# An eight-stage transformer kernel on one core: head 0 of the second attention loaded during the projection, fillers on TensorE, normalisations in halves

### What is the reference?

```python
x = x + L0_attn(h)   # h = layernorm(x) in every line; 16 heads of 64, windows of 128 and 32 global tokens
x = x + h + gate * (softmax over the best 8 of 512 keys) @ values   # h = layernorm(x)
# L1_attn: 16 heads of 8, all 2048 tokens attend to all 2048
q = rope(h @ Wq.T + bq);  k = rope(h @ Wk.T + bk);  v = h @ Wv.T + bv
x = x + softmax(q @ k.T / sqrt(8)) @ v @ Wo.T + bo
x = x + alpha * mlp(h) + (1 - alpha) * (the two best of 8 expert mlps)(h)
```

### Which lines change?

- **`ln_block`**: statistics, aggregation, root, inverse and normalisation are done for tiles 0 to 7 and for tiles 8 to 15, in the order that the diff shows. TensorE runs 17 fp32 matmuls of 128 columns whose result is not used: 11 wait for steps 2, 4, ... 22 of VectorE's statistics, and 6 follow.
- **`project1_block`**: jobs 0 to 3 are now k, 4 to 7 are q. After each store but the first SP waits for the store before it and issues two transfers of 32 KB, head 0's quarter of that job (`load_first`). v is copied by ScalarE without its bias. The block no longer waits for the stores.
- **`attn1_block`**: SP waits for the last stores, loads the last quarter of head 0's q and then heads 1 and 2 as before. TensorE's `rows` wait for all of head 0's k and for the quarter of q that they read. After each of the 64 matmuls of head 0's maxima stands a matmul of a tile of ones, of the same shape, in the other 64 partitions and in another bank; the same after each of the 12 of head 1. `turn_max(0)` moves from before matmul 4 to before matmul 8 of these. The four fp32 matmuls go. GpSimd adds v's bias as it fills `vx`.
- `memory_block`: GpSimd fills the tile of ones, at the end of its program.

```diff
--- before.py
+++ after.py
-            for t in range(NT):
-                nc.vector.bn_stats(m.stats[:, t * 6:t * 6 + 6], m.x[:, t * D:(t + 1) * D]).then_inc(variance_steps, 1)
-
...
+            def stats(half):
+                for t in range(half * HALF, (half + 1) * HALF):
+                    nc.vector.bn_stats(m.stats[:, t * 6:t * 6 + 6], m.x[:, t * D:(t + 1) * D]).then_inc(variance_steps, 1)
+
+            def variances(half, steps):
+                own = slice(half * HALF, (half + 1) * HALF)
+                dve.wait_ge(variance_steps, steps)
+                for t in range(half * HALF, (half + 1) * HALF):
+                    nc.vector.bn_aggr(m.moments[:, t * 2:t * 2 + 2], m.stats[:, t * 6:t * 6 + 6]).then_inc(variance_steps, 1)
+                dve.wait_ge(variance_steps, steps + HALF)
+                nc.vector.tensor_scalar(m.rstd[:, own], mv[:, own, 1], EPS, None, ALU.add).then_inc(variance_steps, 1)
+
+            def invert(half):
+                own = slice(half * HALF, (half + 1) * HALF)
+                dve.wait_ge(std_ready, half + 1)
+                nc.vector.reciprocal(m.rstd[:, own], m.std[:, own]).then_inc(rstd_ready, 1)
+            def normalise(half):
+                dve.wait_ge(rstd_ready, half + 1)
+                for t in range(half * HALF, (half + 1) * HALF):
+                    if t % TPB != POOL_TILE:
+                        nc.vector.tensor_scalar(m.xn[:, t * D:(t + 1) * D], m.x[:, t * D:(t + 1) * D],
+                                                mv[:, t, 0:1], m.rstd[:, t:t + 1], ALU.subtract, ALU.mult).then_inc(xn_ready, 1)
+
+            stats(0)
+            variances(0, HALF)
+            stats(1)
+            invert(0)
+            variances(1, 3 * HALF + 1)
+            normalise(0)
+            invert(1)
+            normalise(1)
...
-            pool.wait_ge(rstd_ready, 1)
             for t in range(POOL_TILE, NT, TPB):
+                pool.wait_ge(rstd_ready, t // HALF + 1)
...
-            act.wait_ge(variance_steps, 2 * NT + 1)
-            nc.scalar.activation(m.std[:, :], m.rstd[:, :], ACT.Sqrt).then_inc(std_ready, 1)
+            for half in range(2):
+                own = slice(half * HALF, (half + 1) * HALF)
+                act.wait_ge(variance_steps, (2 * HALF + 1, 4 * HALF + 2)[half])
+                nc.scalar.activation(m.std[:, own], m.rstd[:, own], ACT.Sqrt).then_inc(std_ready, 1)
             for c in range(NC):
...
+            def keep_clock():
+
+                nc.tensor.matmul(m.psum[:, NC, 0:P], m.ident[:, :], m.ones[:, :], start=True, stop=True)
+
+            for step in range(2, 3 * HALF, 2):
+                pe.wait_ge(variance_steps, step)
+                keep_clock()
+            for _ in range(FILLERS):
+                keep_clock()
...
+            pool.wait_ge(sums_filled, 1)
+            nc.gpsimd.memset(m.fill[:, :].bitcast(F32), 1.0).then_inc(sums_filled, 1)
...
+def load_first(m, sp, u):
+
+    i, c = 1 - u // NC, u % NC
+    cols = slice(c * BANK, (c + 1) * BANK)
+    sp.wait_ge(m.stored[u % 2], 16 * (u // 2 + 1))
+    for j in range(PARTS):
+        part = slice(j * PARTS * HD1, (j + 1) * PARTS * HD1)
+        if i:
+            sp.dma_start(m.kf[part, 0, cols].bitcast(F32), m.k_parts[:, 0:HD1, cols]).then_inc(m.first_k, 16)
+        else:
+            q = m.q_parts[j, 0:HD1, cols].rearrange("(o d) n -> o d n", o=1).broadcast_to([PARTS, HD1, BANK])
+            sp.dma_start(m.qf[part, 0, cols].bitcast(F32), q).then_inc(m.first_q[c], 16)
+
...
-        parts = sb("parts", [P, 2, PARTS, N], F32R)
+        parts = m.parts
...
-        stored = sem("parts_stored")
...
-                i, c = u // NC, u % NC
+                i, c = 1 - u // NC, u % NC
...
-            bv = m.bv[:, :].rearrange("p (o d) -> p o d", o=1).broadcast_to([P, TPB, D])
-            for c in range(NC):
-                dve.wait_ge(v_ready, c + 1)
-                nc.vector.tensor_tensor(m.v1[:, c * TPB:(c + 1) * TPB, :],
-                                        m.psum[:, 6 + c % 2, :].rearrange("p (t d) -> p t d", d=D), bv, ALU.add).then_inc(v_saved, 1)
...
+            for c in range(NC):
+                act.wait_ge(v_ready, c + 1)
+                nc.scalar.activation(m.v1[:, c * TPB:(c + 1) * TPB, :].rearrange("p t d -> p (t d)"), m.psum[:, 6 + c % 2, :],
+                                     ACT.Copy).then_inc(v_saved, 1)
...
                 sp.wait_ge(low_ready, u + 1)

-                sp.dma_start((m.q_parts, m.k_parts)[i].rearrange("s r n -> r s n")[:, :, cols], parts[:, i, :, cols].bitcast(F32)).then_inc(stored, 16)
-            sp.wait_ge(stored, 16 * JOBS)
+                sp.dma_start((m.q_parts, m.k_parts)[i].rearrange("s r n -> r s n")[:, :, cols],
+                             parts[:, i, :, cols].bitcast(F32)).then_inc(m.stored[u % 2], 16)
+                if u >= 1:
+                    load_first(m, sp, u - 1)
...
-        KICK = 4
+        UNITS_OF_CHUNK = TPB * NC
...
-            return LOAD + (h // 4) * (LOAD + 16)
+            return (LOAD if h % 4 else 0) + (h // 4) * (LOAD + 16)
...
-            for h in range(3):
+            sp.wait_ge(m.stored[0], 16 * NC)
+            load_first(m, sp, 2 * NC - 1)
+            for h in range(1, 3):
                 load(h)
             max_rows(0)
             load(3)
...
-                if n == 0:
+                if n == 0 and g == 0:
+                    pe.wait_ge(m.first_k, 16 * PARTS * NC)
+                if g == 0 and n % UNITS_OF_CHUNK == 0:
+                    pe.wait_ge(m.first_q[n // UNITS_OF_CHUNK], 16 * PARTS)
+                if n == 0 and g:
                     pe.wait_ge(loaded[g % 4], load_count(g))
...
+            def keep_clock(g0):
+
+                rows_of = slice(g0, g0 + HALFP)
+                nc.tensor.matmul(m.psum[:, A_B if g0 else TURNING[1], :], m.fill[rows_of, 0:P], m.fill[rows_of, :],
+                                 start=True, stop=True)
+
             for n in range(UNITS):
                 rows(0, n)
+                keep_clock(HALFP)
             for n in range(LEAD):
-                if n == 4:
+                if n == 8:
                     turn_max(0)
                 rows(1, n)
-            for _ in range(KICK):
-                nc.tensor.matmul(m.psum[:, A_B, :], m.ident[:, :], m.xnT[:, 0:BANK], start=True, stop=True)
+                keep_clock(0)
...
-                nc.gpsimd.tensor_copy(vx[:, h % VB, :, 0:HD1], m.v1[:, :, h * HD1:(h + 1) * HD1]).then_inc(vx_ready, 1)
+                bv = m.bv[:, h * HD1:(h + 1) * HD1].rearrange("p (o d) -> p o d", o=1).broadcast_to([P, NT, HD1])
+                nc.gpsimd.tensor_tensor(vx[:, h % VB, :, 0:HD1], m.v1[:, :, h * HD1:(h + 1) * HD1], bv, ALU.add).then_inc(vx_ready, 1)
...
+            m.fill = lb("fill", [P, BANK], F32R)
+            m.parts = lb("parts", [P, 2, PARTS, N], F32R)
+            m.stored = [layer.enter_context(nc.semaphore(f"parts_stored{i}")) for i in range(2)]
+            m.first_k = layer.enter_context(nc.semaphore("first_k"))
+            m.first_q = [layer.enter_context(nc.semaphore(f"first_q{c}")) for c in range(NC)]
```

More of the change, by code:

```diff
@@ L64, in ln_block @@
         POOL_TILE = TPB - 1
+        HALF = NT // 2
+        FILLERS = 6
         mv = m.moments[:, :].rearrange("p (t c) -> p t c", c=2)
@@ L75, in _ @@
         def _(dve):
-            for t in range(NT):
-                nc.vector.bn_stats(m.stats[:, t * 6:t * 6 + 6], m.x[:, t * D:(t + 1) * D]).then_inc(variance_steps, 1)
-            dve.wait_ge(variance_steps, NT)
-            for t in range(NT):
-                nc.vector.bn_aggr(m.moments[:, t * 2:t * 2 + 2], m.stats[:, t * 6:t * 6 + 6]).then_inc(variance_steps, 1)
-            dve.wait_ge(variance_steps, 2 * NT)
-            nc.vector.tensor_scalar(m.rstd[:, :], mv[:, :, 1], EPS, None, ALU.add).then_inc(variance_steps, 1)
```

11 lines of the change are left out of this document (2 added, 9 removed).

### Where does the old version spend its time?

How to read it: one execution, slowest core, us unless ns; L and a number is a source line. 1 busy time by engine, 2 the same in 40 slices (tenths; PEclk the granted TensorE clock), 3 DMA queues, 4 the chain that set the end, 5 groups by cost and what they waited for, 6 DMA issues and landing times. The chain is left out here.

```text
span 1363.3 us, 21964 instructions
## 1 busy us (share of the span) xinstructions
PE 1263.1 (93%) x7908; PEld 714.0 (52%) x7908; DVE 940.9 (69%) x1637; ACT 858.2 (63%) x2394; POOL 186.2 (14%) x364
## 2 busy tenths in 40 slices
PE   4999999999979739999999999999999999994898
PEld 2677777777736423444444444444444444432566
DVE  4566656666558849788888888888888888804300
ACT  2666666665647300587778778778787877892442
POOL 3233333333370220000000000000000000001200
PEclk8999999999979865899999999999999999997899
DMA  2100000000000120000000000000000000000101
GB/s 77 71 10 9 7 4 9 9 4 1 1 2 1 48 106 16 16 16 5 19 20 19 13 8 19 20 19 11 10 19 19 19 4 2 3 4 20 36 0 31
DMA packets 22881, 24.81 MB, mean 18 GB/s; under 512 B 7773, under 2 KB 17885, under 8 KB 21470
## 3 DMA queue, kind: packets, MB, share of 16 engines
q1 hardware_dynamic: 22774, 23.42, 5.4%
HBM read 16.52 MB, written 5.24 MB: 16 GB/s over the span
## 5 line engine op out<-in xcount | busy, mean ns | idle before, releaser
L1076 DVE TENSOR_REDUCE rowmax<-psum 128x1 f32<-128x1024 f32 x512 | 602.8, 1219 | 97.6 <-PE psum L1003 97.5
L1114 ACT ACTIVATE pb<-psum 128x512 f32<-128x512 f32 x1024 | 531.7, 604 | 129.4 <-PE psum L1040 126.5
L1003 PE MATMUL psum<-kf,qf 64*128 64x512 f32 x1024 | 362.8, 453 | 18.8 <-DMA kf<-k_parts 14.0
L1040 PE MATMUL psum<-qf,kf 64*128 64x512 f32 x1024 | 373.6, 440 | 0.9 <-ACT pb L1114 0.9
L1040 PEld LDWEIGHTS psum<-qf,kf 64*128 64x128 f32 x1024 | 170.7, 184 | 272.2 <-ACT pb L1114 252.8
L1028 PE MATMUL psum<-pb,vx 128*32 128x512 f32 x2048 | 273.6, 606 | 0.0
L1003 PEld LDWEIGHTS psum<-kf,qf 64*128 64x128 f32 x1024 | 166.0, 194 | 70.7 <-DVE rowmax L1076 34.7
L500 ACT ACTIVATE pr<-psum,nmax 128x128 f32<-128x128 f32 x256 | 93.7, 366 | 114.4 <-DVE nmax L443 114.3
L538 POOL TENSOR_TENSOR pr<-pr,rtotal 128x256 f32<-128x256 f32 (+1 forms) x256 | 110.5, 452 | 235.7 <-DVE rtotal L451 235.7
L442 DVE TENSOR_REDUCE nmax<-psum 128x2 f32<-128x256 f32 x128 | 53.6, 419 | 65.0 <-PE psum L311 65.0
L1138 POOL CAST nparts<-nfull 128x16 fp32r<-128x16 f32 x16 | 3.1, 197 | 689.5 <-DVE nfull L1085 689.5
(11 more groups left out here) (195 smaller groups left out, 1271.9 us busy)
## 6 DMA issues: line engine op xcount, KB each, us to landing
qf<-q_parts SPq DMA_DIRECT2D x32, 128.0 KB
kf<-k_parts SPq DMA_DIRECT2D x32, 128.0 KB
q_parts<-parts SPq DMA_DIRECT2D x4, 512.0 KB, 2.7
k_parts<-parts SPq DMA_DIRECT2D x4, 512.0 KB, 2.7
cos<-cos_table SPq DMA_DIRECT2D x1, 1024.0 KB, 5.2
sin<-sin_table SPq DMA_DIRECT2D x1, 1024.0 KB, 6.9
attT<-acc SPq DMA_DIRECT2D x64, 16.0 KB
sums<-acc SPq DMA_DIRECT2D x64, 2.0 KB
```

What stands on the lines that cost most here:

```text
L1003: mm = nc.tensor.matmul(m.psum[:, M_B + (u % 2) * 2 + n % 2, :], qf[g0:g0 + HALFP, b, t * P:(t + 1) * P], kf[g0:g0 + HALFP, b, c * BANK:(c ...
L1040: nc.tensor.matmul(m.psum[:, bank, :], kf[g0:g0 + HALFP, b, t * P:(t + 1) * P], qf[g0:g0 + HALFP, b, c * BANK:(c + 1) * BANK], start=True, ...
L1076: nc.vector.tensor_reduce(rowmax[:, g % 2, u // 2, u % 2:u % 2 + 1], m.psum[:, M_B + (u % 2) * 2:M_B + (u % 2) * 2 + 2, :].rearrange("p b ...
L1114: nc.scalar.activation(pb[:, s % 3, c, :], m.psum[:, bank_of[(s, c)], :], ACT.Exp, scale=SCALE).then_inc(exp_ready, 1)
```

### What were the times without the change?

| what | value |
|---|---|
| median of 3 runs | 1362.97 us (1362.65 to 1365.63) |
| the profiled execution's own time, and its span | 1365.2 us, 1363.3 us |
| mean granted TensorE clock | 0.947 |
| busy: PE, DVE, ACT, POOL | 1263.1, 940.9, 858.2, 186.2 us |

### What did the forecast say?

TensorE, busy for 93% of the span, was taken as the bound through its idle, waiting and half-clock time; terms of -12.6, -1.5, -4.2, +0.7, -0.6, -1.2 and -0.3 sum to -19.7, giving 1343.3 us, range 1335.5 to 1349.

### Faster or slower?

The kernel now needs 1.4% less time.

The changed kernel takes **1345.24 us** (median of four runs, 1341.29 to 1346.6) against 1362.95 beside it: a ratio of 0.9861 with the interval 0.9837 to 0.9885, 1.4% faster. The prediction was 1343.3 us, in a range of 1335.5 to 1349.

The account below looks back on a forecast made before the run.

Parts of the forecast that it names:

- The forecast case: In head 0's maxima the clock rises and falls again, at half clock a little over half the time; chance 0.52.
- rival 2: Fillers do nothing and the clock stays at 0.50 in head 0's maxima; 1347.4 us, chance 0.2.
- A: Start of head 0's maxima: early-loaded q and k remove the wait for the transfer after the projection; -12.6 us.
- rival 3: Head 0's data is not there in time at the start of its maxima; 1348.2 us, chance 0.05.
- B: Head 0's maxima: fillers raise the clock part of the time, so reductions come closer together; -1.5 us.
- C: Last maximum to first exponential: unused matmuls go, the turn comes later; -4.2 us.
- rival 1: The clock is full from early on in head 0's maxima; 1339 us, chance 0.2.
- D: First steps of attention 2: without the four unused matmuls they start at half clock; +0.7 us.
- E: The four normalisations: halves and fillers shorten each by 0.2 us; -0.6 us outside the start of the maxima.
- F: Behind the normalisations: a kept clock speeds the memory block's start, -1.2 us, and behind the first normalisation, -0.3 us.
- Rival 4: Fillers run between the pairs of matmuls instead of beside them; slower, 1382 to 1384 us, chance 0.03.
- The edits at nothing: GpSimd's addition in `vx`, filling the tile of ones, and swapping q and k were expected to cost nothing.

Follow-up runs that it names:

- experiment 1: The changed kernel profiled and measured again with no edit; 1347.58 us.
- experiment 4: The changed kernel without the 17 filler matmuls in each normalisation, the halves kept; 1348.12 us.
- experiment 5: The changed kernel with the load of job 6's quarter of q moved from the projection's end to the attention block's start; 1346.12 us.
- experiment 8: The changed kernel with the turn of head 0's maxima before matmul 4 of head 1 instead of 8; 1346.66 us.
- experiment 11: The changed kernel with the four unused fp32 matmuls put back ahead of step 0; 1346.62 us.
- experiment 12: The kernel of experiment 5 with v copied by VectorE instead of ScalarE; 1344.47 us.
- experiment 3: The changed kernel without the 76 filler matmuls beside the maxima of heads 0 and 1; 1347.20 us.
- experiment 2: The kernel before the change with only the early load of head 0 added; 1350.62 us.
- experiment 7: The changed kernel with two fillers instead of one after each matmul of head 0's maxima; 1341.71 us.
- experiment 6: The kernel of experiment 5 plus seven unused matmuls around v's last chunks in the projection, a warm start; 1339.14 us.
- experiment 9: The kernel of experiment 6 with the two fillers a matmul of experiment 7; 1339.56 us.
- experiment 10: The kernel of experiment 9 with the turn of head 0's maxima ahead of matmul 4; 1338.02 us.

### Why was the prediction right?

The sum was -19.7 us on the profiled execution, the measured one -20.4 (1365.2 to 1344.84); by medians it was -19.7 against -17.7, within the range. The forecast case, a clock at its full level for part of the maxima, came in the profiled execution, and that was luck: of the seven profiled executions with one filler and no warm start (the changed kernel and experiments 1, 4, 5, 8, 11 and 12) it came in two. In the other five the maxima went as rival 2 has them, and the median of experiment 1, 1347.58 us, lies at that rival's 1347.4. The mean of the nine runs, 1346.1, lies between the two. What carries the prediction is term A, and its mechanism was right.

- **A, the start: -12.6 predicted with one normalisation's 0.2 in it, -11.7 measured, -12.5 with the third normalisation's 0.7.** The size was right and a sub-step failed: "SP's work per job is [...] 2.2 us of 2.55, so no store is late", which took the 2.7 us of a landing from the trace without small transfers between the stores. They land after 3.6 and 4.0 us, SP was late, and its last issue, not v, ended the block. Experiment 5 shows it: with that issue gone the end follows v, and the start takes 28.43 us instead of 29.26 (28.71 in experiment 1). The error was small in the first trace because v came 0.6 us behind; in experiments 3 and 4 it is 1.6. The transfers themselves were in time, so rival 3 had nothing.
- **B, the maxima: -1.5 predicted, -1.3 measured, -0.3 in experiment 1.** This is the step of the prediction that stands least well. It expected fillers to raise the clock again and again, for a little under half of the time. With one filler the clock rose once in the profiled executions of the changed kernel, after 27.7 us, and of experiment 11, after 24.0; it did not in those of experiments 1, 4, 5, 8 and 12. Without fillers (before, experiments 2 and 3) it rose in none of three, which is too few to show that the two rises are the fillers' work. The 0.3 of experiment 1 is not: experiment 2 has the same 41.33 us without fillers, and both began at full clock. Without a rise the fillers are worth nothing (41.82 us with and without). The gain that they were meant for came by two fillers (experiment 7) or by a full clock from before (experiment 6).
- **C, to the first exponential: -4.2 predicted (-4.8 at full clock), -4.9 measured at full clock, -3.9 in experiment 1.** Both values were in the text. The later turn lengthens this stretch by 1.0 us at half clock (experiment 8) and 1.1 at full clock (9 and 10), and the steps give back 1.1 and 0.8 of it. Two slips of the sum hardly showed: the parts of the way to the copied turn (2.4, 1.2, 0.4 and 0.27) make 4.3 us and not 4.6, and experiment 1 has 4.5; and the lower end of the range, rival 1 with 1.8 us less for v, would be 1337.2 and not 1335.5.
- **D, the first steps without the kick: +0.7 predicted, +0.3 measured, +0.8 with what lies between the last output and the fourth normalisation.** By experiment 11, which differs in the kick alone, its removal costs the steps 1.8 us and gives the turn 2.7. At half clock, by experiments 2 and 8, it is 3.0 against 6.0, and C and D together come to -3.7 in experiment 1 where -3.5 was predicted.
- **E, the normalisations: -0.2 each predicted, -0.4 to -0.7 measured.** This term was too small. The halves give 0.24 in two of the four (experiment 4), which is what was worked out, and the fillers another 0.49, which was not counted: the 12 first transposes run at full clock and don't queue in front of the last four.
- **F, the kept clock behind them: -1.2 predicted at half a chance for the memory block, -2.2 measured.** The whole price of 2.3 came. Experiment 4 loses most of it (65.88 us) without the fillers, yet experiment 2 has it (64.07 us) with the old normalisation. All eleven profiled executions with the normalisation's fillers begin the memory block at full clock, and one of the three without, so the fillers make it likely and chance can do it too. In four of the eleven (experiments 7 to 10) the block took 65.4 to 65.6 us all the same, since a later stretch at half clock, from 403 on, lasted 10.2 us instead of 6.8. Behind the first normalisation, where 0.3 was counted, nothing is seen: attention 1 takes 355.9 us before and 356.1 in experiment 1.
- **Rival 4, fillers that stand in line, fell.** The first pair in the timeline starts at 488.29 on both, and removing the fillers changes neither the busy time nor the time of the maxima at half clock.
- **The edits at nothing** were nothing: GpSimd's addition for the first three heads takes 1.27 us, and it waits for `nfull` afterwards.

**The page against the row.** The trace of before disagreed with the rule that transposes do not count as busy (the Trainium skill, TensorE: Matmul & The Clock Gate, Part 4). Experiment 4 repeats it: TensorE is idle for 6.54 us, then makes 16 transposes from 456.17 to 460.06 at a granted clock of 0.50, has nothing else to do, and the clock is 0.85 on average from 460.0 to 460.9 and 1.00 from 461 to 478. So the trace and not the page held. That sustained activity releases the half clock (the Trainium skill, TensorE: Matmul & The Clock Gate, Part 1) agrees with experiment 7, 3.5 us after its start without gaps, and not with experiments 1 and 3, where TensorE counted as busy for over nine tenths of 28 us at 0.50.

**What stays open:** why the clock rises in one execution after 27.7 us and in another never, and whether one filler a matmul has a part in it; whether it has one in holding the clock in experiment 6; what makes the memory block's later stretch at half clock 3.4 us longer in some executions; and what spreads the runs of one kernel over 3.4 to 6.9 us.

### What carries over to other kernels?

Read the wait at the start of a dense stretch before its insides: 13.5 of the 16.5 us in experiments 1 and 2 came from transfers issued in time, and all the rest of the change together gave 3. Of the 13.5, the start is 12.75. If the clock of a stretch is to be full, warm it before the stretch, in idle time of the stage ahead (7 us here, experiment 6), rather than hope that one filler beside each matmul will raise it (1 us, experiment 3); two, which leave no gap, did (4.4 us, experiment 7). Profile the same kernel twice before a term of 1 or 2 us is credited to an edit: a stretch that got shorter may be paid for in the next one, as with the place of the turn. And when transfers are put between others on a queue that is waited on, price the landing again: it was 4.0 us instead of 2.7.

### What did the runs show of the hardware that was not expected?

- A matmul in the unused 64 rows costs no time: the pairs start 0.00 to 0.04 us apart with the same durations (0.6 to 0.8 us at half clock, 0.39 to 0.50 at full), and the maxima take 41.82 us with and without. The clock rose beside it in two traces of seven. A second one, which leaves no gap, raised it in 3.5 us.
- A full clock that TensorE came with lasted for 36 us at 23.2 us busy (experiment 6), while one at 0.50 did not rise in 28 us at 25.4 busy (experiment 3). One that TensorE had got back 1.6 us before the maxima was lost within 2 us of their start (experiment 1).
- A 512 KB store landed after 3.6 to 4.0 us in the median with two 32 KB transfers between the stores (single ones after up to 5.4, experiment 4), and after 2.7 without.
- The kick of four matmuls returned 1.8 of the 2.7 us that it cost at full clock, and 3.0 of 6.0 at half clock.
- The nine runs of the changed kernel spread over 9.6 us and the four of experiment 3, without the fillers at the maxima, over 0.75: a median of four or five of such a kernel is good for a microsecond or two only. That the fillers are the reason isn't shown.
